# Transformer layer on eight cores: units of two query blocks in turn, filling laid by earliest and latest step, every step in pairs, twelve buffers for the first x tiles

## The diff under test

Units are now taken in another order. In batch 0, windows 0 and 1 alternate unit by unit, then windows 2 and 3 follow. In batch 1 the first twelve units go two of window 0, one of window 1, then the rest of window 1, then windows 2 and 3. The filling is no longer laid window by window: every group has an earliest step (`ready`) and a latest step (`lists`), and `schedule` walks over the steps and, within a budget of matmul time per step, starts whichever ready group has the lowest latest step. All steps run in pairs. The intermediate `o_b` in DRAM has a place for every window, so a store no longer waits for the reads of two windows before. VectorE's side work gets the same allowance in every step. At the beginning twelve x tiles are loaded without a wait, eight of them into the storage that `wut` and `wft` use later, and the norm's small statistics have four buffers instead of two.

```diff
+        self.units = [(0, w, fc) for fc in range(NFC) for w in range(2)]
+        first = [(w, fc) for k in range(4) for w, fc in ((0, 2 * k), (0, 2 * k + 1), (1, k))]
+        self.units += [(1, w, fc) for w, fc in first + [(1, fc) for fc in range(4, NFC)]]
+        for b in range(NB):
+            at = 16 + 32 * b
+            self.units[at:at] = [(b, w, fc) for w in (2, 3) for fc in range(NFC)]
+        self.pos = {g: u for u, g in enumerate(self.units)}
...
-        for b in range(NB):
-            for w in range(NW):
-                self.window(b, w)
+        self.schedule()
...
+    def cost(g):
+        return {"V": 0.12, "X": 0.06, "L": 0.06, "A": 0.06}.get(g[0], 0.216)
...
+        for n in range(NIT - 2):
+            late = (NUN // 4 * NST + 24 + PACE0 * n if n < TB else
+                    NUN // 2 * NST + 10 + PACE1 * (n - TB) if n < NTC else
+                    NUN // 2 * NST + 202 + PACE2 * (n - NTC))
...
+    def budget(s):
+        return (0.6 if s < 64 else 0.5 if s < NUN // 4 * NST else 0.56 if s < NUN // 2 * NST else
+                0.72 if s < NUN // 2 * NST + 192 else 0.48 if s < NGL else 0.7)
+
+    def schedule(self):
+        self.wq_order = [(b, w, fc) for b in range(NB) for w in (0, 2, 3) for fc in range(NFC)]
+        want = self.lists()
+        now, left, spare, bank = None, 0.0, 0.0, [-9, -9]
+        part = 0
+        for s in range(3, NG):
+            left = min(left, 0.0) + self.budget(s)
+            if s % 2:
+                left += min(spare, 0.3)
+            while left > 0:
+                if now is None:
+                    some = [v[0] for v in want.values() if v and self.ready(v[0][1]) <= s]
+                    if not some or 2 * (bank[-2] // 2 + 1) > s:
+                        break
+                    now, part = min(some)[1], 0
+                    want[now[0]].pop(0)
+                    self.enter(now)
+                    self.fill[s].append((now, 0, 0))
+                elif not self.fill[s] or self.fill[s][-1][0] != now:
+                    self.fill[s].append((now, part, part))
+                part += 1
+                left -= self.cost(now)
+                self.fill[s][-1] = (now, self.fill[s][-1][1], part)
+                if part == self.parts(now):
+                    bank = [bank[-1], s]
+                    self.done[now] = s
+                    now = None
+            spare = max(left, 0.0)
...
-            room = min(room, 0.5) + (1.5 if k < 112 and wi % NW == 0 else 1.1 if s >= NGL else 1.0)
+            room = min(room, 0.5) + 1.05
...
-    o_d = nc.dram_tensor("o_b", [2, D, 512], BF16).ap()
+    o_d = nc.dram_tensor("o_b", [NB * NW, D, 512], BF16).ap()
...
+    hx = [xt[j][:] for j in range(4)]
+    hx += [t[:].bitcast(F32)[:, j * D:(j + 1) * D] for t in (wut, wft) for j in range(4)]
+    hx += hx[:4]
...
-        for tc in range(4):
-            e.dma_start(xt[tc][:], x_d[0, tc * 128:(tc + 1) * 128, :]).then_inc(ld_x[tc], 16)
+        for tc in range(12):
+            e.dma_start(hx[tc], x_d[0, tc * 128:(tc + 1) * 128, :]).then_inc(ld_h[tc], 16)
...
-        for tc in range(NTC - 4):
-            e.wait_ge(ln1a, tc + 1)
-            e.dma_start(xt[tc % 4][:], x_d[0, (tc + 4) * 128:(tc + 5) * 128, :]
-                        ).then_inc(ld_x[tc % 4], 16)
+        for tc in range(12, NTC):
+            e.wait_ge(ln1a, tc - 11)
+            e.dma_start(hx[tc], x_d[0, tc * 128:(tc + 1) * 128, :]).then_inc(ld_h[tc - 12], 16)
...
         def paired(s):
-            return s // (NFC * NST) % NW == 0
+            return True
```

More of the change, by code:

```diff
@@ L26 @@
 QR = 10
+TB = 9
+PACE0, PACE1, PACE2 = 25, 34, 22
 EPS = 1e-5
@@ L54, in __init__ @@
         self.head = [[] for _ in range(4)]
-        self.tail = []
         self.done = {}
[L57 to L64, removed]
+        self.units = [(0, w, fc) for fc in range(NFC) for w in range(2)]
[5 more added lines that the diff above has]
+        self.pos = {g: u for u, g in enumerate(self.units)}
         for c in range(4):
@@ L108, in weight @@
     @staticmethod
[L109 to L154, removed]
@@ L156, in ln_step @@
+    def cost(g):
+        return {"V": 0.12, "X": 0.06, "L": 0.06, "A": 0.06}.get(g[0], 0.216)
     @staticmethod
     def ln_step(tc):
[L158 to L168, removed]
-            for fc in range(NFC):
[L170 to L204, removed]
@@ new lines, in ln_step, with turn_step, lists @@
+        return 24 + 14 * tc
+    @staticmethod
+    def turn_step(tc):
+        return NUN // 2 * NST - 124 + 4 * tc
+    def lists(self):
+        q = [(0, w, fc) for fc in range(1, NFC) for w in range(2)]
+        q += [(0, w, fc) for w in (2, 3) for fc in range(NFC)]
+        q += [(1, w, fc) for fc in range(NFC) for w in range(2)]
+        q += [(1, w, fc) for w in (2, 3) for fc in range(NFC)]
+        want = {"Q": [], "K": [], "V": [], "Y": [], "A": [], "X": [], "F": [], "L": []}
+        for b, w, fc in q:
+            u = self.pos[(b, w, fc)]
+            late = NST * u - 12
+            if b == 0 and w == 3:
+                late = min(late, NST * (self.pos[(0, 3, 0)] - 1) + 2 * fc)
+            want["Q"].append((late, ("Q", b, w, fc)))
+        for i in range(len(want["Q"]) - 2, -1, -1):
+            late, g = want["Q"][i]
+            want["Q"][i] = (min(late, want["Q"][i + 1][0] - 6), g)
+        for b in range(NB):
+            for fc in range(NFC):
+                if b or fc:
+                    want["K"] += [(NST * self.pos[(b, 0, fc)] - 12, ("K", b, fc, i))
+                                  for i in range(4)]
+            for p in range(4):
+                if b or p:
+                    want["V"] += [(NST * self.pos[(b, 0, 2 * p)] - 22 + i, ("V", b, p, i))
+                                  for i in range(8)]
+        for n in range(NIT - 2):
+            late = (NUN // 4 * NST + 24 + PACE0 * n if n < TB else
+                    NUN // 2 * NST + 10 + PACE1 * (n - TB) if n < NTC else
+                    NUN // 2 * NST + 202 + PACE2 * (n - NTC))
+            for k in "YXF":
+                want[k] += [(late, (k, n, h)) for h in range(2)]
+        for n in range(NG // 8 - 1):
+            if n % 2 or 8 * n >= NGL:
+                want["A"].append((8 * n, ("A", n)))
+        for tc in range(NTC):
+            want["L"] += [(self.ln_step(tc) + 20, ("L", tc, h)) for h in range(2)]
+        return want
@@ new lines, in ready @@
+    def ready(self, g):
+        end = self.done.get
+        k = g[0]
+        if k == "K":
+            _, b, fc, i = g
+            t = end(("K", b, fc - 2, 3), -9) + 8 if fc > 1 else end(("K", b - 1, fc + 6, 3), -9) + 8
+            if b:
+                t = max(t, NST * (self.pos[(0, 3, fc)] + 1) + 1, self.turn_step(4 * i + 3) + 8)
+            return t
+        if k == "V":
+            _, b, p, i = g
+            t = end(("V", b, p - 2, 7), -9) + 10 if p > 1 else end(("V", b - 1, p + 2, 7), -9) + 10
+            if b:
+                t = max(t, NST * (self.pos[(0, 3, 2 * p + 1)] + 1) + 3,
+                        self.turn_step(2 * i + 1) + 8)
+            return t
+        if k == "Q":
+            _, b, w, fc = g
+            t = NST * (self.pos[(b, w, fc)] - QR + 1) + 2
+            i = self.wq_order.index((b, 0 if w == 1 else w, fc))
+            if i > 1:
+                pb, pw, pf = self.wq_order[i - 2]
+                t = max(t, end(("Q", pb, 1 if pw == 0 else pw, pf), -9) + 8)
+            if b and w < 2 and fc == 0:
+                t = max(t, self.turn_step(4 * w + 3) + 8)
+            return t
+        if k == "A":
+            return 8 * g[1] + 10
+        if k == "L":
+            return self.ln_step(g[1]) + 10
+        _, n, h = g
+        if h:
+            return end((k, n, 0))
+        if k == "Y":
+            b, w = n // NTC, n // 4 % 4
+            if n >= NIT - 4:
+                t = NGL + NFC * NST // 2 + 16
+            else:
+                t = NST * (self.pos[(b, w, NFC - 1)] + 1) + 14
+            if n:
+                t = max(t, end(("Y", n - 1, 1), 9999) + 6)
+            if n > 1:
+                t = max(t, end(("F", n - 2, 1), 9999) + 9, end(("Y", n - 2, 1)) + 7)
+            return t
+        if k == "X":
+            return end(("Y", n, 1), 9999) + 11
+        return max(end(("X", n, 1), 9999) + 3, end(("F", n - 1, 1), 9999 if n else -9) + 6)
@@ new lines, in budget @@
+    @staticmethod
+    def budget(s):
[29 more added lines that the diff above has]
+            spare = max(left, 0.0)
+        assert now is None and not any(want.values()), (now, want)
@@ L209, in services @@
         self.pool = [[] for _ in range(NG + len(self.tail) + 1)]
-        self.wq_order = [(b, w, fc) for b in range(NB) for w in (0, 2, 3) for fc in range(NFC)]
-        chain = []
+        chain, stored = [], set()
         cost = {"ev": 0.75, "norm": 0.65, "mk": 0.25, "mq": 0.25, "weff": 0.75, "La": 0.7, "Lb": 1.2, "Lc": 0.9,
@@ L259, in after @@
                 if g[2] == 1:
```

(86 more changed lines are left out.)

## What the kernel has to compute

```python
x = L0_attn_x                                  # (16, 2048, 1024) float32
# --- attention on a layer norm, 16 heads of 64 ---
n = _layernorm(x, axis=-1)
keys    = n @ jnp.triu(Wk).T
queries = n @ jnp.tril(Wq).T
values  = n @ Wv.T                             # each to (b, t, 16, 64)
dot = jnp.einsum('bqhs,bkhs->bhqk', queries, keys) * 0.125
att = jax.nn.softmax(dot, axis=-1)
out = jnp.einsum('bhqk,bkhs->bqhs', att, values).reshape(b, t, e)
x = x + _layernorm(out @ Wu.T + bu)
# --- linear layer on a layer norm ---
m = _layernorm(x, axis=-1)
result = jnp.einsum('bsd,od->bso', m, weight)
pooled = m.reshape(b, t, 16, 64).sum(axis=-2)
x = x + _layernorm(result + pooled @ disha)
```

## Where the time went without the edit

| What | Value |
|---|---|
| Time, median of 3 runs | 1384.92 us (1384.6 to 1385.91) |
| The profiled execution | 1381.87 us; span 1380.3 us, core 5 |
| TensorE busy | 1233.7 us (89%) |
| ScalarE busy | 1038.3 us (75%) |
| VectorE busy | 762.0 us (55%) |
| Granted clock, mean of core 5 | 0.973 |
| Exponentials (L739) | 1024, mean 1032 ns, 274.5 us idle before them; first at 45.3 us, last at 1331.6 us |
| Exponentials recorded by stretch | 50:100 23; 100:160 42; 160:220 47; 480:540 57; 660:720 37; 720:780 33; 1200:1260 53 |
| Matmuls, 512 columns | Y 480, F 480, Q 288, K 288 |
| Matmuls, 256 columns | V 1024 |
| DMA busy share | 0.81 from 0 to 50 us, 0.43 from 50 to 100 us, at most 0.38 after |
| Waits of TensorE, 0:100 us | 26.7 us for ScalarE's `lnxt` and `lnb` |

### Its profile

The page is one execution under the profiler, slowest core; times in us unless marked ns, Lnnn a source line. Parts: engine busy times, 40 slices in busy tenths (PEclk is TensorE's granted clock), DMA queues, the critical chain, the costliest instruction groups (busy, mean ns, idle before and its releaser), DMA issues.

```text
span 1380.3 us, 42458 instructions; the slowest of 8 cores (1373.5 to 1380.3 us)
## 1 busy us (share of the span) xinstructions
PE 1233.7 (89%) x15680; PEld 663.2 (48%) x15680; DVE 762.0 (55%) x1547; ACT 1038.3 (75%) x1075; POOL 122.5 (9%) x237
## 2 busy tenths in 40 slices
PE   3899998999989999999999888889998999999974
PEld 2556664444444444444665555444444444444431
DVE  5533434577657765765355555346553665376655
ACT  5666669888888989986645555788988988988740
POOL 2211100010101000000000000000000100000000
PEclk9999999999999999999999998899999999999986
DMA  7635413332242315431312101131213121311110
GB/s 206 128 59 87 76 24 80 87 99 79 81 119 75 107 52 161 98 82 42 81 23 37 44 18 37 38 74 45 64 30 79 27 59 36 92 53 52 56 68 31
DMA packets 86644, 96.13 MB, mean 70 GB/s; under 512 B 53424, under 2 KB 67760, under 8 KB 86448
## 3 DMA queue, kind: packets, MB, share of 16 engines
q1 hardware_dynamic: 73776, 75.58, 18.1%
q0 software_dynamic: 12672, 17.83, 9.3%
HBM read 82.38 MB, written 28.84 MB: 81 GB/s over the span
## 4 chain that ended last, share of the span: by engine, by line
PE 65%; DVE 11%; ACT 9%; issue 8%; DMA 5%; POOL 1%; DVEq 1%; ACTq 0%; POOLq 0%; SPq 0%
PE psO L549 17%; PE psS L520 16%; ACT pt L739 8%; PE psF L633 8%; PE psF L601 8%; PE psF L642 7%; PE psF L589 4%; PE psF L578 4%; DMA yt<-x 1%; DMA o_b<-obt 1%; DVE lnx L817 1%; DMA aot<-o_b 1%; DMA out<-xt 1%; DVE ft L835 1%; DVE yt L829 1%
## 5 line engine op out<-in xcount | busy, mean ns | idle before, releaser
L739 ACT ACTIVATE pt<-psS 128x1024 bf16<-128x1024 f32 x1024 | 1000.3, 1032 | 274.5 <-PE psS L523 244.3
L520 PE MATMUL psS<-qf,kfm 64*128 64x256 bf16 x2048 | 384.3, 275 | 36.6 <-ACT pt L739 32.9
L549 PE MATMUL psO<-vp,pt 128*128 128x65 bf16 x8192 | 415.3, 196 | 1.2 <-DVE vp L794 0.6
L549 PEld LDWEIGHTS psO<-vp,pt 128*128 128x128 bf16 x8192 | 306.4, 98 | 192.6 <-issue 192.4
L523 PE MATMUL psS<-qf,kfm 64*128 64x256 bf16 x2048 | 386.9, 276 | 0.0
L520 PEld LDWEIGHTS psS<-qf,kfm 64*128 64x128 bf16 x2048 | 124.1, 94 | 308.5 <-issue 288.9
L633 PE MATMUL psF<-wut,aot 128*128 128x512 bf16 x480 | 140.5, 386 | 17.8 <-DMA aot<-o_b 11.5
L642 PE MATMUL psF<-wft,lnx 128*128 128x512 bf16 x480 | 138.7, 382 | 3.5 <-DVE lnx L817 3.3
L601 PE MATMUL psF<-wvb,lnxt 128*128 128x256 bf16 x1024 | 122.1, 273 | 0.0
L523 PEld LDWEIGHTS psS<-qf,kfm 64*128 64x128 bf16 x2048 | 120.6, 94 | 0.0
L601 PEld LDWEIGHTS psF<-wvb,lnxt 128*128 128x128 bf16 x1024 | 96.5, 98 | 13.0 <-issue 0.2
(11 more groups left out here) (83 smaller groups left out, 884.4 us busy)
## 6 DMA issues: line engine op xcount, KB each, us to landing
xt<-x SPq DMA_DIRECT2D x60, 512.0 KB, 4.0
out<-xt SPq DMA_DIRECT2D x32, 512.0 KB, 2.7
aot<-o_b SPq DMA_DIRECT2D x30, 256.0 KB, 3.4
o_b<-obt SPq DMA_DIRECT2D x56, 128.0 KB, 2.5
wvb<-wv POOLq DMA_DIRECT2D x8, 512.0 KB, 5.8
ln_b<-lnt SPq DMA_DIRECT2D x16, 256.0 KB, 2.1
lnxt<-ln_b SPq DMA_DIRECT2D x16, 256.0 KB, 4.8
yt<-x SPq DMA_DIRECT2D x4, 512.0 KB, 8.7
```

The lines of the kernel that those rows point to most:

```text
L520: e.matmul(ps[:, i * 256:(i + 1) * 256], kfm[0:64, k0:k0 + 128], qf[0:64, q0:q0 + 256], start=(i == 0), stop=True, tile_position=(0, 0), s ...
L549: m = e.matmul(ps[:, c0:c0 + 65], p[:, h * 512 + i * 256 + qb * 128: h * 512 + i * 256 + (qb + 1) * 128], vp[:, v0:v0 + 65], start=(kc == ...
L739: e.activation(pt[s % 4][:, :], psS[s % 2][:, :], AF.Exp, scale=SCALE).then_inc(p_exp, 1)
```

## Forecast, written ahead of the run

TensorE, nearly always busy, and ScalarE were to bound evenly filled steps about equally (1.04 and 1.03 us), taken as 1.14. 1385 - 97 (steps) - 6 (head) = 1282 us, shaded to 1288 for the clock; range 1255 to 1335.

## Measured

The kernel now needs 5.5% less time.

The changed kernel takes 1309.09 us (median of 4 runs, 1308.81 to 1310.82), against 1385.41 us for the kernel before beside it: ratio 0.945, 95% interval 0.9438 to 0.9463, 76 us less. The profiled execution has a span of 1307.4 us.

What follows compares the result with a forecast made beforehand.

Steps and rivals of the forecast that it cites:

- thinning: First window of the second batch: thick filling makes steps 1.82 us against about 1.1 elsewhere; spreading it evenly saves time.
- friction: Thick window of the second batch: 1.82 us per step where 1.52 was expected, 20% from evictions and small groups.
- 1.14 us for a step: Steps after 100 us: ideal 1.04 us raised to 1.14 for unevenly ready filling, evictions and transfers.
- 97 us for the steps after 100 us: The 998 steps after 100 us fall from 1235 to 1138 us, 97 us less.
- 0.60 us for a paired step without filling: TensorE's time per paired step without filling, taken as 0.60 us from a reading of 0.58 to 0.67.
- the 0.17 us: Part of a pair's 1.33 us without filling: the second score waiting for ScalarE, about 0.17 us.
- 0.68 against 0.60 us: TensorE's time per step without filling: 0.68 us unpaired, 0.60 us with all steps paired.
- the average of TensorE's work (1.04 us): All steps paired and evenly filled: 0.60 + 0.44 = 1.04 us per step, the same as ScalarE's 1.03.
- The head: Beginning of the kernel: x tiles arrive late, DMA engines are 81% busy, so loading ahead gives perhaps 6 us.
- The tail: End of the kernel: its 45 us stay as they are.
- The clock: TensorE's granted clock: lower under denser matmuls, so the forecast was shaded from 1282 to 1288 us.
- The forecast of the other side: Every step: the thick window's 20% waits spread, 1.04 becomes 1.25 us, about 1390 us in all; chance of slower 0.03.

## Afterwards

### Why the prediction was right, and which term was mis-sized

**The main cause.** The kernel became 76 us faster, and the largest part that a run isolates, 33 us, comes from thinning: matmuls that had been packed into the first 64 steps and into the second batch's first 128 steps were moved to where ScalarE's time hides them, which the new order of units allows. Those two stretches took 335.5 us and now take 255.8, and the stretches that took the matmuls up cost 21 us more. Going back to the old order of units, which forces both stretches thick, took 1342.18 us against 1309.09, 33 us more. Thickening the second stretch alone, all else kept and VectorE's side work given room, took 1331.85 us, 22.8 us more. The prediction named this cause and its direction, and its 1288 us, with a range of 1255 to 1335, missed 1309.09 by 21. But thinning is less than half of the gain. With the old order put back 43 us of it remained, and with the second stretch filled as before (0.89 us per step against 0.87) that stretch still took 205.0 us, 17 us less than in the kernel before. The prediction had called that surplus friction and did not ask what a new schedule would do to it.

**The term that was mis-sized: 1.14 us for a step.** From the first to the last exponential 65.4 us were saved, where the prediction had 97 us for the steps after 100 us. Steps 64 to 1022 took 1.18 us each, not 1.14. The prediction built the sum from 0.60 us for a paired step without filling, near the low end of the 0.58 to 0.67 that it had read; the low end leaves out the 0.17 us that the second scores of a pair waited for ScalarE. These waits are common, 191 of them in the changed kernel, and rose from 32.9 to 70.7 us; and pairs with 1.0 us of filling take 2.41 us, that is 0.70 us per step without filling. Measured by itself, pairing all steps is worth 22 us in the new timetable and loses 17 us in the old one, where the prediction's 0.68 against 0.60 us, for 768 steps, would have been some 60 us.

**ScalarE as a floor under every pair.** The prediction set the average of TensorE's work (1.04 us) beside 1.03 us for ScalarE. Two things were off there. 1.03 us is how long one exponential lasts; in a row without a gap they start 0.92 us apart. And the two engines may not be averaged over the run: two steps never take less than about 1.81 us, and with two score buffers nothing is saved up from a thin pair for a thick one. The sum of the longer of the two engines, pair by pair, with 1.88 us for ScalarE and 1.20 us plus filling for TensorE, gave +23 us for the thickened second stretch and +28 us for the old order, and +22.8 and +33 were measured. Part of this agreement is luck. For the changed kernel the same sum comes to 1115 us where the steps took 1220, and with the prices measured (1.82 us for a pair without filling, and 1.41 us plus filling, as pairs with 1.0 us of it take) the two differences become 10 and 16 us. So the floor is shown, and what thinning brings is known from the two runs, not from this sum.

**The head: 6 us forecast, 6.6 us measured.** Loading twelve x tiles ahead, with four sets of statistics, shows in steps 0 to 63 (95.6 us with the old beginning, 90.7 with the new). The first exponential hardly moved: 45.3 us in the kernel before, 45.2 after, 46.5 with the old beginning put back. The match is closer than it deserves: between the profiled cores the tail also differed, 45.9 against 41.3 us, and it differs by as much between cores that run the same kernel.

**The tail, said to stay at 45 us.** On the profiled cores it shortened by 7.5 us (48.8 to 41.3); the medians of the eight cores are 46.4 us before (45.7 to 48.8) and 41.3 after (41.2 to 45.8), so about 5 us. That was not foreseen, and no part of the change aims at it: the wait for `ob` (a unit's output) there fell from 3.8 to 1.0 us, and two runs of matmuls went at full clock instead of about half. The chain of waits, before:

```profile
1338.46 5.48 PE psF L633 x16
...
1363.63 6.54 PE psS L708 x16
```

and after:

```profile
1270.54 3.41 PE psF L680 x15
...
1293.64 3.63 PE psS L755 x16
```

**The clock, shaded down by 6 us.** It went the other way: 0.973 to 0.986 on the profiled cores. Waits of TensorE go with a lower clock here, and there were fewer: with the second stretch thickened, the mean clock was 0.90 from 700 to 896 us, where TensorE waited for VectorE, and 1.00 over that stretch once VectorE's side work had room and these waits were gone.

**The forecast of the other side** was that waits of 20%, as in the thick stretch before, would spread to every step (1390 us). They did not. But the price was real: thick filling with VectorE's side work rationed by steps as in the changed kernel took 1384.67 us, the whole gain, 53 us of it from that rationing alone. In the changed kernel such waits for `lnb` ahead of X and L groups come to 2.7 us.

**What stays open.** Of the 76 us, 33 go with the order of units, 22 with the pairs and 6.6 with the beginning, each taken back alone; these needn't add up. The rest, about 14 us, wasn't isolated: groups cut into smaller pieces and spaced for pairs, the place of its own for every window in `o_b`, and the tail are candidates. The waits of TensorE ahead of all `psF` groups fell from 62 to 28 us, the sums of the list of waits; Y's wait for its transfer was 11.5 us of them before and is off the list after. That points to the schedule and the places, without telling them apart. Why pairs gain in the new timetable and lose in the old one is open too; the schedule's two clauses for pairs were not taken out by themselves.

### What to carry to other kernels

Where one engine sets a floor under every short stretch and another does the filling, compare the two stretch by stretch, not over the run: moving work from thick to thin stretches gains only what lay above the floor. Read the floor from the distance between starts, not from the length of one instruction. If deadlines force a thick stretch, change the order of the main work so that they move apart. When filling is moved, let the side work of the third engine go with it, since a ration by steps turns a long step into a backlog that is paid at once; and measure a regrouping of the main loop together with the timetable, since here the same one was worth -22 or +17 us.

### What the runs showed of the hardware that was not expected

The granted clock of TensorE can fall behind a wait, which adds to the wait's price. With the filling of the second batch's first 128 steps thickened, after a wait of 11.06 us, the score matmuls took 0.42 instead of 0.27 us, and the mean clock from 700 to 896 us was 0.90, against 1.00 over that stretch where the waits were taken away. In the tail before, from 1331 to 1338 us TensorE was busy for 2.03 of 7 us, and the clock was then 0.65, a mean of its two levels of 1.2 and 2.4 GHz, in the next matmuls:

```profile
1331.00:1338.00 7.00, 2.03 (x32) 1.22 (x31) 4.50 (x10) 1.08 (x2) 0.55 (x1) 0.82 0.06 24
1338.00:1344.00 6.00, 5.54 (x18) 2.12 (x19) 1.70 (x3) 0.00 (x0) 0.00 (x0) 0.65 0.53 175
...
1363.60:1370.00 6.40, 6.37 (x16) 2.20 (x16) 2.31 (x3) 0.00 (x0) 0.38 (x1) 0.53 0.21 84
```

After, busy for 2.10 of 4 us ahead of the same matmuls, they had 1.00:

```profile
1266.00:1270.00 4.00, 2.10 (x42) 1.31 (x38) 1.30 (x5) 1.20 (x2) 0.00 (x0) 1.00 0.35 135
1270.50:1274.00 3.50, 3.46 (x17) 1.57 (x17) 1.39 (x2) 0.00 (x0) 0.00 (x0) 1.00 0.42 150
...
1293.60:1297.30 3.70, 3.61 (x16) 1.50 (x16) 2.31 (x3) 0.00 (x0) 0.38 (x1) 1.00 0.00 0
```

The Trainium skill, "TensorE: Matmul & The Clock Gate", section "HAM oscillation — how this bites in real kernels", tells of a matmul kernel whose waits between short bursts drop TensorE to half clock each time; the rows from 1331 us on agree. The last matmuls of both tails are harder: 18 us of like work lay ahead of them (busy 10.5 and 10.2 us, clock 0.81 in both), and yet they got 0.53 before and 1.00 after. The kernel alone doesn't decide it: in the same executions the last sixteen took 3.6 us on cores 6 and 7 of the kernel before too, and 6.5 us on core 7 of the changed kernel. Why one core gets one clock and one the other isn't shown here.
